# Transformer block on eight cores: an attention opening in another order, and a shift that is added on VectorE

## The chip, the cores and the metric

The kernel runs on the 8 cores of one Trainium2 chip, as one program on each core, without any exchange between them. A core has five engines with queues of their own: TensorE (PE; its weight loads are shown apart, as PEld), VectorE (DVE), ScalarE (ACT), GpSimd (POOL) and SyncE (SP), which here only starts transfers. Engines wait for one another by semaphores. The metric is the device time of the slowest core in microseconds (us), the median over runs. "Tile" means 128 tokens.

## The reference

```python
def reference(x, W, w1, b1, w2, b2, wr, br):      # x: 2 x 1024 x 128
    x = x + 0.5 * ffn(layernorm(x))
    x = x + attention(layernorm(x))
    x = x + 0.5 * ffn(layernorm(x))
    return x

def layernorm(x):  return (x - mean(x)) / sqrt(var(x) + 1e-05)

def ffn(x):                                       # 4 experts, hidden width 512, top 2
    logits = x @ wr + br
    vals, idx = top_k(logits, 2);  gates = softmax(vals)
    h = gelu(x @ w1[e] + b1[e])                   # for each expert e
    y = h @ w2[e] + b2[e]
    c = gelu(b1) @ w2 + b2;  c_sum = sum of c over experts
    return sum over the two taken of gate * (y - c[idx] + c_sum)

def attention(x):
    probs = softmax(x @ x.T / sqrt(128))
    mask = probs < 0.01
    casimir = broadcast(sum(probs where mask)) @ W.T
    kept = (probs where not mask) / (its sum + 1e-09)
    return kept @ x + 0.01 * casimir
```

## The kernel before

A core has one batch of 1024 tokens, its own 256 first: tiles 0 and 1 are its own, tiles 2 to 7 the rest. It computes the first FFN for all 1024 tokens (every core of a batch does that again, so that nothing is exchanged), the attention of its own 256 queries over the 1024 keys, and the second FFN for its own 256 tokens.

The first FFN is cut into 32 units (`UNITS`, of two hidden tiles by 256 tokens or one by 512), the second into units 32 to 39; units of one expert and one chunk of tokens form a share (`SHARES`, 0 to 8 in the first FFN, 9 to 12 in the second). For each unit TensorE computes h (`up`: the products `xT_hi*w_hi`, `xT_hi*w_lo`, `xT_lo*w_hi` of rounded high parts and low rests), ScalarE the gelu, ScalarE and VectorE the split of h into high and low (`h_hi`, `h_lo`), and TensorE three units later (`LAG`) the second product (`down`). "Direct" units multiply h whole. Up to share 6 the result y stands with the features in the partitions; VectorE multiplies it, with `y_shift` added, by the gates (`gate`), sums are added on GpSimd or VectorE, and `back` transposes the sum to rows, which `residual` adds to X. From share 7 on y comes in rows (`by_rows`): `shift_rows` writes `y_shift`, spread over all tokens by a transposing matmul, into the bank, `rows_down` adds the products, and `residual_by_rows` multiplies by the row's gate and adds to X. `y_shift` is, per expert, c_sum less what b1 alone gives.

The norms go in four steps: `norm_stats` and `norm_var` on VectorE (statistics, aggregate, then an instruction that adds epsilon to the variance), `rstd` on GpSimd (power of -0.5), `normalise` on VectorE. The attention takes the keys in three parts (`PARTS`): tiles 0 to 3 (part 0), 4 and 5 (part 1), 6 and 7 (`END`). TensorE transposes a normalised part (`normed_T`), ScalarE copies it (`aT`), TensorE computes the scores of query tile q (`scores(c, q)`), ScalarE their exponentials with row sums (`exp`), VectorE the threshold (`threshold(q)`, which needs all three sums) and the kept values (`keep(q, i)`, in pieces of 256, 256, 512 for q = 0 and 512, 512 for q = 1), TensorE transposes these (`kept_T`), ScalarE copies (`keptT`), TensorE multiplies by the keys (`attend`). VectorE then takes the sums, the vacuum term and the residual, tile by tile, and the norm of the second FFN.

No planner is at work: each engine's program is one list written by hand, with semaphore counts, and what stands in a list waits for what stands ahead of it. SyncE and ScalarE start the loads: x0, w1_first0, x1, b1, w1_first1 and so on, in blocks of one array `data`; ScalarE's part is

```python
load_w1_first(0)
act.dma_start(b1_col[:], block_of("b1")).then_inc(b1_in, 16)
load_w1_first(1)
act.dma_start(const_in[:], block_of("consts")).then_inc(consts_in, 16)
```

Of the kernel before, what the change touches and what calls it, by code (L numbers as in the profile page):

```python
# [6 lines left out]
F32R = mybir.dt.float32r  # L7
# [17 lines left out]
BLOCKS = [("x0", 256), ("w1_first0", 256), ("x1", 256), ("b1", 16), ("w1_first1", 256), ("w1_1", 512), ("w2_0", 512),  # L25
# [9 lines left out]
def build(nc, data, out):  # L35
# [87 lines left out]
    with ExitStack() as ctx:  # L123
# [15 lines left out]
        w1_raw, w1_hi, w1_lo = sb("w1_raw", [P, E, H]), sb("w1_hi", [P, E, H], F32R), sb("w1_lo", [P, E, H], F32R)  # L139
# [4 lines left out]
        b1_col = sb("b1_col", [P, K])  # L144
# [4 lines left out]
        neg_half = sb("neg_half", [P, NT])  # L149
        before = sb("before", [P, E, E])  # L150
        c_exp, c_sum, y_shift = sb("c_exp", [P, E]), sb("c_sum", [P, 1]), sb("y_shift", [P, E])
# [10 lines left out]
        class Norm:  # L162

            def __init__(self, kind):
                self.stats = sb(f"{kind}_stats", [P, NT, 6])
                self.mean_var = sb(f"{kind}_mean_var", [P, NT, 2])
                self.var_eps = sb(f"{kind}_var_eps", [P, NT])
# [3 lines left out]
                self.eps_done = sem(f"{kind}_eps_done")  # L171
                self.rstd_done = sem(f"{kind}_rstd_done")
                self.y_done = sem(f"{kind}_normed_done")
# [32 lines left out]
        b1_in, consts_in = sem("b1_in"), sem("consts_in")  # L206
# [3 lines left out]
            sem(n) for n in ("zeroed", "ident_done", "before_done", "ones_done", "warm_zero"))  # L210
        wr_zero, wr_hi_done, wr_done = sem("wr_zero"), sem("wr_hi_done"), sem("wr_done")
# [6 lines left out]
            sem(n) for n in ("xT_ps", "own_xT_done", "xT_hi_done", "xT_lo_done", "logit_ps"))  # L218
        router, tanh_done = sem("router"), sem("tanh_done")
# [9 lines left out]
        keptT_ps, keptT_done, att_ps_done, att_small, att_vac, att_out = (  # L229
            sem(n) for n in ("keptT_ps", "keptT_done", "att_ps_done", "att_small", "att_vac", "att_out"))  # L230
# [39 lines left out]
        assert END_UNITS == [FFN1_UNITS - 2, FFN1_UNITS - 1]  # L270
# [3 lines left out]
        def part_of(part, transposed):  # L274

            first, n = X_PARTS[part]
            return transposed[:, first * P:(first + n) * P]

# [25 lines left out]
        SCORE_ORDER = [(0, q) for q in range(OT)] + [(c, q) for q in range(OT) for c in range(1, NPART)]  # L304

        def scored(c, q):

            return SCORE_ORDER.index((c, q)) + 1

# [18 lines left out]
        def _(sp):  # L328
# [5 lines left out]
            def load_w1(e):  # L334
                sp.dma_start(w1_raw[:, e, :], block_of(f"w1_{e}")).then_inc(w1_in[e], 16)
# [29 lines left out]
        def _(pe):  # L365
# [29 lines left out]
            def own_ups(t):  # L395
# [4 lines left out]
                for u in range(FFN1_UNITS, FFN1_UNITS + OWN_EARLY):  # L400
# [3 lines left out]
                    for i, k in enumerate(ks):  # L404
                        cols = slice((k % HT) * P, (k % HT + 1) * P)
                        last = mm(h_ps[:, u % NBUF, i * n + t * P:i * n + (t + 1) * P], w1_raw[:, e, cols],  # L406
# [3 lines left out]
            def shift_rows(share):  # L410

                _, e, _, n, _ = SHARES[share]
                pe.wait_ge(gated, share - YBUF + 1 + (share == LAST_SHARE))
                pe.wait_ge(c_step, 3)
                if share == LAST_ROW_SHARE:
                    pe.wait_ge(h_gelu, FFN1_UNITS)
                for t in range(n // P):
                    mm(rows_ps(share, t), y_shift[:, e:e + 1].to_broadcast([P, P]), ident[:],
                       start=(t == 0 or share in (LAST_ROW_SHARE, LAST_SHARE)), stop=False, is_transpose=True)

            def rows_down(u, tiles):

                _, _, ks, _, n, share = UNITS[u]
                for t in tiles:
                    for i, k in enumerate(ks):
                        last = mm(rows_ps(share, t), h_full[:, u % NBUF, i * n + t * P:i * n + (t + 1) * P], w2_raw[:, k, :],  # L426
                                  start=False,
# [8 lines left out]
            def down(u):  # L436
# [3 lines left out]
                if by_rows(share):  # L440
                    if first:
                        shift_rows(share)
# [59 lines left out]
            def back(count, C):  # L502

                if count == BACK_FIRST:
                    pe.wait_ge(y_sum_done, ADDS_OF_FIRST)
                    pe.wait_ge(c_step, 3)
# [19 lines left out]
            def normed_T(c):  # L526
# [5 lines left out]
                for t in range(n):  # L532
                    pe.wait_ge(att_norm.y_done, first + t + 1)
# [3 lines left out]
            def scores(c, q):  # L537

                pe.wait_ge(aT_done, c + 1)
                if c < END:  # L540
                    pe.wait_ge(h_gelu, FFN1_UNITS - NBUF + OT * q + c + 1)
                mm(scores_at(c, q), aT[:, q * P:(q + 1) * P], aT[:, keys(c)], start=True, stop=True).then_inc(score_ps, 1)
# [35 lines left out]
            for u in range(END_UNITS[0]):  # L578
# [8 lines left out]
                if u == 9:  # L587
                    b1_shares()
                if u == 26:
                    back(BACK_FIRST, 0)  # L590
                down(u)


            back(BACK_BASE, 1)
            shift_rows(LAST_ROW_SHARE)
# [9 lines left out]
            W_row_sums()  # L605
            normed_T(END)
            for c, q in SCORE_ORDER[OT:]:
                scores(c, q)
# [14 lines left out]
            shift_rows(OWN_SHARE)  # L623
# [15 lines left out]
        def _(act):  # L639
# [12 lines left out]
            def gelu(u):  # L652
                _, _, ks, _, n, _ = UNITS[u]
                b = u % NBUF
                act.wait_ge(h_up, u + 1)
                wait(act, h_used, u - NBUF + 1)
# [38 lines left out]
            def w1_first_hi(half):  # L695
# [3 lines left out]
                copy(w1_hi[:, 0, cols], w1_raw[:, 0, cols]).then_inc(w1_hi_done, 1)  # L699

            def w1_split_hi(e):
                act.wait_ge(w1_in[e], 16)
                copy(w1_hi[:, e, :], w1_raw[:, e, :]).then_inc(w1_hi_done, 1)
# [19 lines left out]
            def load_w1_first(half):  # L723

                cols = slice(half * H // 2, (half + 1) * H // 2)
                act.dma_start(w1_raw[:, 0, cols], block_of(f"w1_first{half}")).then_inc(w1_first_in[half], 16)

            load_w1_first(0)
            act.dma_start(b1_col[:], block_of("b1")).then_inc(b1_in, 16)
# [3 lines left out]
            w1_first_hi(0)  # L733
            x_hi(0)
            w1_first_hi(1)
            x_hi(1)
            act.wait_ge(b1_in, 16)
# [532 lines left out]
```

## Time and profile before

| | |
|---|---|
| runs, us | 95.16, 93.47, 93.92 |
| median, us | 93.92 |
| profiled execution, us | 93.13 |
| its span on the slowest core (core 2), us | 91.3 |
| spans of the eight cores, us | 90.3 to 91.3 |
| granted TensorE clock, mean of each core | 0.998 to 1.000 of full speed |
| busy: PE, DVE, ACT, POOL | 85.1, 62.7, 57.3, 20.8 us |

The span goes from the first to the last instruction of a core; the time of an execution is longer by what lies around it, here 1.83 us. A busy TensorE isn't the same as a limit: the chain, which is followed back from the last instruction to what released it, tells which engine the end waited for in each stretch, and the timeline with its releasers in brackets tells why an engine stood idle. All rows below are of core 2.

### The profile page before, as it was taken

To read this page: it belongs to the slowest core of one execution; us is meant where nothing else is said; L and a number is where in the kernel's file an instruction comes from. 1 tells how busy PE (TensorE), PEld (TensorE's weight loads), DVE (VectorE), ACT (ScalarE), POOL (GpSimd) and SP (SyncE) were. 2 spreads that over 40 slices of the span, in tenths; PEclk is the share of its full clock that TensorE was granted. 3 is DMA by queue.
4 is the path that set the end of the run, shared out by engine and by line. 5 is a ranking of instruction groups with operands and counts; after the bars stand their busy time and mean duration, and the time that the engine had idled before them with its cause. 6 is when DMAs were issued, how large, how long until landed. Compare 5 with 4: busy or idle time off the path is not lost.

```text
span 91.3 us, 1545 instructions; the slowest of 8 cores (90.3 to 91.3 us)
## 1 busy us (share of the span) xinstructions
PE 85.1 (93%) x497; PEld 71.3 (78%) x497; DVE 62.7 (69%) x210; ACT 57.3 (63%) x123; POOL 20.8 (23%) x33
## 2 busy tenths in 40 slices
PE   3999999979999999999999999997979989999990
PEld 3756898846868888888888999972649969999980
DVE  2185549987979997979987979879299662620141
ACT  0614998655789668687696747527765776974300
POOL 5033370560000096655050004044000220000000
PEclk9999999999999999999999999999999999999999
DMA  1989930000920003910000000000000000000001
GB/s 40 210 186 297 304 143 4 0 11 18 344 104 0 0 11 111 305 43 0 0 0 7 0 0 0 0 0 4 0 0 7 0 0 0 0 0 7 0 0 57
DMA packets 2863, 5.05 MB, mean 55 GB/s; under 512 B 680, under 2 KB 1576, under 8 KB 2600
## 3 DMA queue, kind: packets, MB, share of 16 engines
q1 hardware_dynamic: 2136, 4.56, 16.2%
q10 hardware_dynamic: 720, 0.41, 1.9%
q8 instruction: 4, 0.07, 0.3%
q14 instruction: 3, 0.02, 0.1%
HBM read 4.80 MB, written 0.16 MB: 54 GB/s over the span
## 4 chain that ended last, share of the span: by engine, by line
PE 79%; DMA 7%; DVE 6%; issue 2%; ACT 1%; ACTq 1%; DVEq 0%
PE y_ps L426 10%; PE h_ps L389 9%; PE h_ps L392 9%; PE h_ps L386 9%; DMA w_raw<-data 7%; PE y_ps L465 6%; PE y_ps L462 6%; PE y_ps L467 6%; PE y_ps L466 6%; PE h_ps L406 3%; PE y_ps L559 2%; PE prep_ps L559 2%; PE h_ps L549 2%; DVE X L1026 2%; DVE att_stats L855 1%
## 5 line engine op out<-in xcount | busy, mean ns | idle before, releaser
L975 DVE TENSOR_TENSOR h_lo<-h_ps,h_hi 128x512 fp32r<-128x512 f32 x22 | 15.1, 686 | 3.1 <-ACT h_ps L664 2.8
L660 ACT ACTIVATE h_hi<-h_ps,b_col 128x512 fp32r<-128x512 f32 x17 | 11.7, 689 | 7.3 <-PE h_ps L392 6.6
L664 ACT ACTIVATE h_full<-h_ps,b_col 128x256 f32<-128x256 f32 (+1 forms) x28 | 12.2, 496 | 5.2 <-PE h_ps L392 5.2
L386 PE MATMUL h_ps<-xT_hi,w_hi 128*128 128x512 f32 (+1 forms) x40 | 15.4, 385 | 0.0
L664 ACT ACTIVATE h_ps<-h_ps,b_col 128x512 f32<-128x512 f32 x22 | 14.4, 656 | 0.8 <-PE h_ps L392 0.8
L389 PE MATMUL h_ps<-xT_hi,w_lo 128*128 128x512 f32 (+1 forms) x40 | 14.0, 350 | 0.1
L392 PE MATMUL h_ps<-xT_lo,w_hi 128*128 128x512 f32 (+1 forms) x40 | 14.1, 352 | 0.0
L426 PE MATMUL y_ps<-w_raw,h_full 128*128 128x128 f32 x88 | 11.3, 275 | 0.0
L426 PEld LDWEIGHTS y_ps<-w_raw,h_full 128*128 128x128 f32 x88 | 10.5, 191 | 0.0
L465 PE MATMUL y_ps<-h_hi,w_lo 128*128 128x512 f32 x22 | 8.9, 407 | 0.6 <-issue 0.6
L386 PEld LDWEIGHTS h_ps<-xT_hi,w_hi 128*128 128x128 f32 x40 | 7.5, 188 | 2.1 <-issue 0.5
L389 PEld LDWEIGHTS h_ps<-xT_hi,w_lo 128*128 128x128 f32 x40 | 7.5, 188 | 1.8 <-issue 0.5
L467 PE MATMUL y_ps<-h_hi,w_hi 128*128 128x512 f32 x22 | 8.7, 394 | 0.0
L466 PE MATMUL y_ps<-h_lo,w_hi 128*128 128x512 f32 x22 | 8.7, 393 | 0.0
L392 PEld LDWEIGHTS h_ps<-xT_lo,w_hi 128*128 128x128 f32 x40 | 7.5, 188 | 1.2 <-DVE xT_lo L879 0.2
L1026 DVE SCALAR_TENSOR_TENSOR X<-y_ps,row_gates,X 128x128 f32<-128x128 f32 x11 | 3.5, 347 | 7.2 <-PE y_ps L426 7.1
L796 POOL TENSOR_TENSOR w_lo<-w_raw,w_hi 128x512 fp32r<-128x512 f32 x3 | 3.9, 1297 | 16.1 <-DVE y_sum L989 12.3
L814 POOL TENSOR_TENSOR ffn_rstd<-ffn_var_eps,neg_half 128x2 f32<-128x2 f32 (+2 forms) x5 | 3.6, 724 | 15.1 <-DVE ffn_var_eps L864 15.1
L566 PE MATMUL h_ps<-warm 128*128 128x512 f32 x13 | 5.6, 601 | 1.5 <-DVE warm L1110 1.5
L462 PE MATMUL y_ps<-h_full,w_raw 128*128 128x256 f32 (+1 forms) x20 | 6.1, 421 | 0.0
L814 POOL TENSOR_TENSOR att_rstd<-att_var_eps,neg_half 128x1 f32<-128x1 f32 (+2 forms) x4 | 3.0, 750 | 13.6 <-DVE att_var_eps L864 13.6
L801 POOL TENSOR_TENSOR w_lo<-w_raw,w_hi 128x512 fp32r<-128x512 f32 x4 | 5.1, 1295 | 3.8 <-DVE tanh_in L941 3.5
(151 smaller groups left out, 163.2 us busy)
## 6 DMA issues: line engine op xcount, KB each, us to landing
gate_all<-gate_dram SPq DMA_DIRECT2D x2, 1024.0 KB, 6.1
w_raw<-data SPq DMA_DIRECT2D x7, 256.0 KB, 7.8
X<-data SPq DMA_DIRECT2D x2, 128.0 KB, 3.5
w_raw<-data ACTq DMA_DIRECT2D x2, 128.0 KB, 5.3
X<-data SPq DMA_DIRECT2D x1, 256.0 KB, 8.6
const_in<-data ACTq DMA_DIRECT2D x1, 70.0 KB, 7.7
y<-X ACTq DMA_DIRECT2D x1, 64.0 KB, 1.6
y<-X SPq DMA_DIRECT2D x1, 64.0 KB, 1.6
```

The source lines that it names most:

```text
L386: mm(ps, hi, hi_x, start=True, stop=False)
L389: mm(ps, lo, hi_x, start=False, stop=False)
L392: last = mm(ps, hi, lo_x, start=False, stop=True)
L426: last = mm(rows_ps(share, t), h_full[:, u % NBUF, i * n + t * P:i * n + (t + 1) * P], w2_raw[:, k, :], start=False, stop=(k % HT == HT - ...
L462: last = mm(ps, w2_raw[:, k, :], h_full[:, b, cols], start=start, stop=stop)
L465: mm(ps, w2_lo[:, k, :], hi, start=start, stop=False)
L466: mm(ps, w2_hi[:, k, :], lo, start=False, stop=False)
L467: last = mm(ps, w2_hi[:, k, :], hi, start=False, stop=stop)
L660: nc.scalar.activation(h_hi[:, b, cols], h_ps[:, b, cols], ACT.Gelu, bias=b1_col[:, k:k + 1])
L664: last = nc.scalar.activation(full[:, b, cols], h_ps[:, b, cols], ACT.Gelu, bias=b1_col[:, k:k + 1])
L814: gp.tensor_tensor(norm.rstd[:, t], norm.var_eps[:, t], neg_half[:, t], ALU.pow).then_inc(norm.rstd_done, 1)
L975: ve.tensor_tensor(h_lo[:, b, :], h_ps[:, b, :], h_hi[:, b, :], ALU.subtract).then_inc(h_lo_done, 1)
```

## The change

Seven edits come together.

1. b1 is stored behind the second half of the first expert's w1; one load brings both, and ScalarE starts three loads in place of four. `w1_first_hi(1)` (ScalarE) and `w1_first_lo(1)` (VectorE) move ahead of the split of the first tokens.
2. The statistics of a row get a third, empty group whose variance term is epsilon times the width, so the aggregate gives variance plus epsilon; the instruction that added epsilon goes, in every norm. VectorE writes that group with four memsets at the start.
3. `shift_rows` goes. `shift_broadcast` transposes `y_shift` once for the four experts at unit 12 (TensorE), ScalarE copies it to `shift_all`, and VectorE adds shift times gate to X: four `add_shift` for tiles 4 to 7 at units 18, 19, 21 and 22, eight for the own tiles ahead of share 9's residual.
4. Keys 4 and 5 are normalised by ScalarE (scale and bias of an Identity), the bias being computed by VectorE in `shift_of_norm`.
5. The transposition of the base sum, `back(BACK_BASE, 1)`, stands ahead of the last tile of share 7's rows, and VectorE's residual of it ahead of that share's.
6. Scores come part by part, (1,0), (1,1), (END,0), (END,1), where (1,0), (END,0), (1,1), (END,1) stood; the exponentials and copies of ScalarE and the threshold, kept pieces and sums of VectorE stand in a new order, the sums separately for each query tile.
7. Some waits that other waits already imply are gone.

The core of the diff:

```diff
-            act.dma_start(b1_col[:], block_of("b1")).then_inc(b1_in, 16)
             load_w1_first(1)
...
             w1_first_hi(0)
+            w1_first_hi(1)
             x_hi(0)
-            w1_first_hi(1)
...
-                dve.wait_ge(norm.var_done, part)
-                tiles = slice(first, first + n)
-                ve.tensor_scalar(norm.var_eps[:, tiles], norm.mean_var[:, tiles, 1], LN_EPS, None,
-                                 ALU.add).then_inc(norm.eps_done, 1)
...
-            def shift_rows(share):
...
-                for t in range(n // P):
-                    mm(rows_ps(share, t), y_shift[:, e:e + 1].to_broadcast([P, P]), ident[:],
-                       start=(t == 0 or share in (LAST_ROW_SHARE, LAST_SHARE)), stop=False, is_transpose=True)
+            def shift_broadcast():
+                pe.wait_ge(c_step, 3)
+                for e in range(E):
+                    last = mm(prep_ps[:, e * P:(e + 1) * P], y_shift[:, e:e + 1].to_broadcast([P, P]), ident[:],
+                              start=True, stop=True, is_transpose=True)
+                last.then_inc(shift_ps, 1)
...
+                if u == 12:
+                    act.wait_ge(shift_ps, 1)
+                    copy(shift_all[:].rearrange("p e d -> p (e d)"), prep_ps[:]).then_inc(shift_done, 1)
...
+            def add_shift(e, tile, row, count):
+                if count == 1:
+                    dve.wait_ge(shift_done, 1)
+                wait(dve, shift_added, count - (OT if tile < OT else NT))
+                xt = X[:, tile, :]
+                ve.scalar_tensor_tensor(out=xt, in0=shift_all[:, e, :], scalar=row_gates[:, row, e:e + 1], in1=xt,
+                                        op0=ALU.mult, op1=ALU.add).then_inc(shift_added, 1)
...
+            def shift_of_norm():
+                dve.wait_ge(att_norm.rstd_done, 2)
+                first, n = PARTS[1]
+                ve.scalar_tensor_tensor(out=neg_mean_rstd[:], in0=att_norm.mean_var[:, first:first + n, 0], scalar=-1.0,
+                                        in1=att_norm.rstd[:, first:first + n], op0=ALU.mult, op1=ALU.mult).then_inc(nmr_done, 1)
...
+            def normalise_part1():
+                act.wait_ge(nmr_done, 1)
+                first, n = PARTS[1]
+                for t in range(first, first + n):
+                    nc.scalar.activation(aN[:, t, :], X[:, t, :], ACT.Identity, bias=neg_mean_rstd[:, t - first:t - first + 1],
+                                         scale=att_norm.rstd[:, t:t + 1]).then_inc(part1_done, 1)
...
-        SCORE_ORDER = [(0, q) for q in range(OT)] + [(c, q) for q in range(OT) for c in range(1, NPART)]
+        SCORE_ORDER = [(c, q) for c in range(NPART) for q in range(OT)]
+        EXP_ORDER = [(0, 0), (0, 1), (1, 0), (END, 0), (1, 1), (END, 1)]
...
+            dve.wait_ge(row_gates_done, 2)
+            for e in range(E):
+                for t in range(OT):
+                    add_shift(e, t, t, GT + OT * e + t + 1)
             for share in range(OWN_SHARE, len(SHARES)):
                 residual_by_rows(share)
```

On ScalarE, from the last gelu of the first FFN to the last kept piece (`aT` is a transposed part of the keys, `expS` the exponentials, `keptT` a transposed kept piece), there stood before:

```order
L645 ACT_TABLE_LOAD
L645 ACTIVATE exp_warm<-ones 128x1
L641 ACTIVATE aT<-prep_ps 128x512
L715 ACTIVATE expS,Z_part<-h_ps 128x512 x2
L641 ACTIVATE aT<-y_ps 128x256 x2
L715 ACTIVATE expS,Z_part<-h_ps 128x256
L715 ACTIVATE expS,Z_part<-y_ps 128x256
L715 ACTIVATE expS,Z_part<-h_ps 128x256
L715 ACTIVATE expS,Z_part<-prep_ps 128x256
L641 ACTIVATE keptT<-h_ps 128x256 x2
L641 ACTIVATE keptT<-h_ps 128x512 x2
```

and on the same engine, at the same place, there stands now:

```order
L673 ACTIVATE aT<-prep_ps 128x512
L746 ACTIVATE aN<-X,neg_mean_rstd,att_rstd 128x128 x2
L755 ACTIVATE expS,Z_part<-h_ps 128x512
L673 ACTIVATE aT<-y_ps 128x256
L755 ACTIVATE expS,Z_part<-h_ps 128x512
L673 ACTIVATE aT<-y_ps 128x256
L755 ACTIVATE expS,Z_part<-h_ps 128x256
L755 ACTIVATE expS,Z_part<-y_ps 128x256
L755 ACTIVATE expS,Z_part<-h_ps 128x256
L673 ACTIVATE keptT<-h_ps 128x256
L755 ACTIVATE expS,Z_part<-prep_ps 128x256
L673 ACTIVATE keptT<-h_ps 128x256
```

The copies of the key parts stand between the exponentials, two normalisations have come in, and the last exponential (from `prep_ps`: part `END`, query tile 1) stands behind the first copy of a kept piece.

On VectorE, from the thresholds to the vacuum terms (`Z` are row sums, `kept` the kept values, `den` and `vac` the sums that the residual needs), there stood before:

```order
L1064 TENSOR_SCALAR Z_thresh<-Z_part,Z_early 128x1
L1071 SCALAR_TENSOR_TENSOR kept,kept_part<-expS,Z_thresh 128x512 x3
L1077 TENSOR_TENSOR Z<-Z_part,Z_early 128x2
L1080 TENSOR_REDUCE kept_sum<-kept_part 128x1 x2
L1083 RECIPROCAL inv_Z<-Z 128x2
L1085 SCALAR_TENSOR_TENSOR den<-Z,kept_sum 128x2
L1087 TENSOR_TENSOR vac<-Z,kept_sum 128x2
L1089 TENSOR_TENSOR vac_share<-vac,inv_Z 128x2
L1090 RECIPROCAL inv_den<-den 128x2
L1095 SCALAR_TENSOR_TENSOR X<-w_sum_all,vac_share,X 128x128 x2
```

and on VectorE there stands now, from the second threshold on:

```order
L1124 TENSOR_SCALAR Z_thresh<-Z_part,Z_early 128x1
L1138 TENSOR_TENSOR Z<-Z_part,Z_early 128x1
L1140 RECIPROCAL inv_Z<-Z 128x1
L1131 SCALAR_TENSOR_TENSOR kept,kept_part<-expS,Z_thresh 128x512
L1146 TENSOR_REDUCE kept_sum<-kept_part 128x1
L1148 TENSOR_TENSOR vac<-Z,kept_sum 128x1
L1149 SCALAR_TENSOR_TENSOR den<-Z,kept_sum 128x1
L1152 TENSOR_TENSOR vac_share<-vac,inv_Z 128x1
L1154 RECIPROCAL inv_den<-den 128x1
L1159 SCALAR_TENSOR_TENSOR X<-w_sum_all,vac_share,X 128x128
L1131 SCALAR_TENSOR_TENSOR kept,kept_part<-expS,Z_thresh 128x512
```

The second threshold has moved behind the last kept piece of query tile 0, and the sums and the vacuum term of that tile stand ahead of the last kept piece of tile 1.

## Rows read from the trace of the kernel before

**Rows 1.** The page: the span, and the chain's shares by engine.

```profile
span 91.3 us, 1545 instructions; the slowest of 8 cores (90.3 to 91.3 us)
PE 79%; DMA 7%; DVE 6%; issue 2%; ACT 1%; ACTq 1%; DVEq 0%
```

**Rows 2.** Timeline, opening: start and duration (us), engine, line, operation [idle before <-releaser].

```profile
1.19 0.46 ACTq L729 DMA_DIRECT2D b_col<-data  x1
...
7.11 0.39 ACT L641 ACTIVATE xT_hi<-prep_ps 128x256 fp32r<-128x256 f32 x1 [2.10 <-PE prep_ps L478]
...
9.39 0.19 PEld L389 LDWEIGHTS h_ps<-xT_hi,w_lo 128*128 128x128 f32 x1 [0.27 <-DVE w_lo L885]
...
10.72 1.29 POOL L796 TENSOR_TENSOR w_lo<-w_raw,w_hi 128x512 fp32r<-128x512 f32 x1 [2.88 <-ACT w_hi L641]
```

**Rows 3.** The chain's pieces in order of time: start, duration, what.

```profile
1.67 6.77 DMA w_raw<-data
...
19.19 0.56 issue
```

**Rows 4.** DMA issues: queue, count, KB each, median us to landing.

```profile
X<-data SPq DMA_DIRECT2D x2, 128.0 KB, 3.5
...
b_col<-data ACTq DMA_DIRECT2D x1, 8.0 KB, 3.8
```

**Rows 5.** Timeline, opening, chunk 1's norm, the router, w2's low parts.

```profile
12.40 0.17 DVE L864 TENSOR_SCALAR ffn_var_eps<-ffn_mean_var 128x4 f32<-128x4 f32 x1
...
12.65 1.01 POOL L814 TENSOR_TENSOR ffn_rstd<-ffn_var_eps,neg_half 128x4 f32<-128x4 f32 x1 [0.64 <-DVE ffn_var_eps L864]
...
17.12 2.53 POOL L801 TENSOR_TENSOR w_lo<-w_raw,w_hi 128x512 fp32r<-128x512 f32 x2 [3.46 <-DVE tanh_in L941]
...
17.56 0.89 DVE L950 SCALAR_TENSOR_TENSOR gates<-tanh_out,taken 128x16 f32<-128x16 f32 x1
```

**Rows 6.** Timeline, units of the first FFN.

```profile
45.67 1.30 POOL L809 TENSOR_TENSOR y_sum<-y_sum,y_gated 128x512 f32<-128x512 f32 x1 [2.25 <-DVE y_gated L989]
...
48.40 0.69 DVE L975 TENSOR_TENSOR h_lo<-h_ps,h_hi 128x512 fp32r<-128x512 f32 x1 [0.69 <-ACT h_ps L664]
...
51.34 0.39 PE L466 MATMUL y_ps<-h_lo,w_hi 128*128 128x512 f32 x1
```

**Rows 7.** Timeline, attention opening, to the first threshold.

```profile
60.30 0.70 POOL L814 TENSOR_TENSOR att_rstd<-att_var_eps,neg_half 128x2 f32<-128x2 f32 x1 [3.97 <-DVE att_var_eps L864]
...
60.62 1.94 PE L542 MATMUL h_ps<-aT 128*128 128x512 f32 x4
...
63.12 0.49 PE L534 MATMUL y_ps<-ident,aN 128*128 128x128 f32 x2 [0.56 <-DVE aN L870]
...
65.50 0.38 ACT L715 ACTIVATE expS<-y_ps 128x256 f32<-128x256 f32 x1 [0.20 <-PE y_ps L542]
...
66.08 0.21 DVE L1064 TENSOR_SCALAR Z_thresh<-Z_part,Z_early 128x1 f32<-128x1 f32 x1 [0.59 <-ACT expS L715]
```

**Rows 8.** Timeline, kept scores, second threshold to the transposes of the last piece.

```profile
67.22 0.21 DVE L1064 TENSOR_SCALAR Z_thresh<-Z_part,Z_early 128x1 f32<-128x1 f32 x1
...
67.35 0.86 ACT L641 ACTIVATE keptT<-h_ps 128x256 f32<-128x256 f32 x2 [0.51 <-PE h_ps L549]
...
68.01 0.75 DVE L1071 SCALAR_TENSOR_TENSOR kept<-expS,Z_thresh 128x512 f32<-128x512 f32 x1
...
69.47 0.22 DVE L1080 TENSOR_REDUCE kept_sum<-kept_part 128x1 f32<-128x3 f32 x2
...
70.40 0.61 DVE L1095 SCALAR_TENSOR_TENSOR X<-w_sum_all,vac_share,X 128x128 f32<-128x128 f32 x2
...
70.62 0.60 PE L549 MATMUL y_ps<-ident,kept 128*128 128x128 f32 x4
```

**Rows 9.** Timeline, second FFN: a residual by rows and share 10's shift transposes.

```profile
80.88 0.61 DVE L1026 SCALAR_TENSOR_TENSOR X<-y_ps,row_gates,X 128x128 f32<-128x128 f32 x2 [1.03 <-PE y_ps L426]
...
81.28 0.23 PEld L418 LDWEIGHTS y_ps<-ident,y_shift 128*128 128x128 f32 x2
```

More of the change, by code:

```diff
@@ L441, in down @@
                     if first:
-                        shift_rows(share)
+                        rows_bank_free(share)
                     pe.wait_ge(h_gelu, u + 1)
@@ L588, in _ @@
                     b1_shares()
+                if u == 12:
+                    shift_broadcast()
                 if u == 26:
                     back(BACK_FIRST, 0)
-                down(u)
+                if u < BACK_UNIT:
+                    down(u)
+            pe.wait_ge(h_gelu, BACK_UNIT + 1)
+            rows_down(BACK_UNIT, range(OT - 1))
             back(BACK_BASE, 1)
-            shift_rows(LAST_ROW_SHARE)
+            rows_down(BACK_UNIT, range(OT - 1, OT))
+            rows_bank_free(LAST_ROW_SHARE)
             pe.wait_ge(h_gelu, FFN1_UNITS)
@@ L605, in _ @@
             W_row_sums()
+            for q in range(OT):
+                scores(1, q)
             normed_T(END)
-            for c, q in SCORE_ORDER[OT:]:
-                scores(c, q)
+            for q in range(OT):
+                scores(END, q)
             kept_T(0, 0)
@@ L622, in _ @@
             x_T(OWN_PART + 1)
[L623 removed]
+            rows_bank_free(OWN_SHARE)
             for u in OWN_FIRST:
@@ L759, in _ @@
                     tanh(1)
+                if u == 12:
+                    act.wait_ge(shift_ps, 1)
+                    copy(shift_all[:].rearrange("p e d -> p (e d)"), prep_ps[:]).then_inc(shift_done, 1)
             load_exp_table()
             aT_copy(0)
[L763 to L764 removed]
+            normalise_part1()
+            exp(0, 0)
             aT_copy(1)
+            exp(0, 1)
             aT_copy(END)
[L767 to L771 removed]
+            exp(1, 0)
+            exp(END, 0)
+            exp(1, 1)
+            keptT_copy(0, 0)
+            exp(END, 1)
+            for i in range(1, len(PIECES[0])):
+                keptT_copy(0, i)
+            for i in range(len(PIECES[1])):
+                keptT_copy(1, i)
             load_gelu_table()
@@ L854, in norm_stats, with norm_var @@
                 for t in range(first, first + n):
-                    ve.bn_stats(norm.stats[:, t, :], X[:, t, :]).then_inc(norm.stats_done, 1)
-            def norm_var(norm, part, first, n, tiles_before):
+                    ve.bn_stats(norm.stats[:, t, 0:6], X[:, t, :]).then_inc(norm.stats_done, 1)
+            def norm_var(norm, first, n, tiles_before):
                 for i in range(n):
@@ L1192, in _ @@
                 norm_stats(att_norm, tile, 1)
-                norm_var(att_norm, c + 1, tile, 1, tile)
-            for c in range(1, len(ATT_NORMS)):
+                if t == 0:
+                    shift_of_norm()
+                norm_var(att_norm, tile, 1, tile)
+            for c in range(2, len(ATT_NORMS)):
                 normalise(att_norm, aN, c + 1, *ATT_NORMS[c])
@@ L1197, in _ @@
             early_sum(0)
-            for q in range(OT):
-                if q == 0:
-                    threshold(0)
-                for i in range(len(PIECES[q])):
-                    keep(q, i)
-                    if q == 0 and i == 0:
-                        early_sum(1)
-                    if q == 0 and i == 1:
-                        threshold(1)
-            attention_sums()
-            for q in range(OT):
-                attention_vacuum(q)
+            threshold(0)
+            keep(0, 0)
+            keep(0, 1)
+            early_sum(1)
+            keep(0, 2)
+            threshold(1)
+            full_sum(0)
+            keep(1, 0)
+            kept_sums(0)
+            attention_vacuum(0)
+            keep(1, 1)
             attention_out(0)
             own_norm_start(0)
+            full_sum(1)
+            kept_sums(1)
+            attention_vacuum(1)
             normalise(ffn_norm, ffn_normed, OWN_PART + 1, 0, 1)
```

178 lines of the change are left out of this document (97 added, 81 removed).

## The prediction

> **What bounds the kernel now.** I read the page's chain first, since it says which engine's time is worth anything: 79% of the 91.3 us span stands on TensorE, the rest in small pieces of DMA, VectorE and issue [rows 1]. Its longest pieces off TensorE are in the opening: 6.77 us for the second half of the first expert's weights, and 0.56 at 19.19 where TensorE waits [rows 3]. Then I walked TensorE's timeline behind 9.39 us for idle stretches over 0.3 us: that one, 0.56 before 63.12, where it waits for normalised keys [rows 7], and two shorter ones behind the scores; no others. So what leaves TensorE's queue counts in full where the queue is packed, and what leaves VectorE or ScalarE counts only if it ends one of these holes sooner.
>
> Each part below is reckoned on the clock of the trace before, as if it alone had changed.
>
> **Opening, the load.** The merged load takes the second place on ScalarE's queue, where b1 was issued at 1.19 [rows 2]. When it lands, L, is the first unknown. From below: b1, 8 KB from that very place, needed 3.8 us, and the loads of x, 128 KB, 3.5 at the median [rows 4], so L is 5.0 at the least. From above: w1_first1 needs 6.77 now [rows 3]; added to 1.19 that is 7.96. I take 5.3, near the rows of the same place or the same size. ScalarE now rounds this half (about 0.43, as a copy of that width at 67.35 [rows 8]) before it copies the first transposed tokens, so that copy, at 7.11 [rows 2], is held up only if L is above 6.65. With 5.3 it isn't, and TensorE's matmul at 9.39, which waited 0.27 for VectorE's low part of that half [rows 2], loses its wait. The gain is eaten at 19.19 [rows 3]: that stall ends when GpSimd has made two low parts of w2, at 17.12 + 2.53 = 19.65 [rows 5], however early TensorE comes.
>
> **Opening, the epsilon.** What moves this stall is the instruction at 12.40. It stands between VectorE's aggregates and GpSimd's power at 12.65 [rows 5]; without it the power, the tokens of chunk 1, the router and GpSimd's 17.12 come about 0.21 earlier (0.17 and a part of the semaphore's step). Term **-0.21**; bounds -0.25 (12.65 less 12.40) and 0, if VectorE isn't what 17.12 waits for. The empty third group costs four memsets while VectorE waits for its first tokens, and aggregates over 9 values in place of 6, which I cost at nothing: as many instructions as before, of a length that the start of an instruction dominates.
>
> **Middle.** shift_broadcast puts four transposes on TensorE at unit 12, where it is packed. A pair of such transposes takes 0.23 (81.28 [rows 9]), so four cost **+0.43**. ScalarE's copy of 128x512 (below twice the 0.43 of half its width [rows 8]) and four additions on VectorE, of some 0.3 each (0.61 for two of that shape [rows 9]), lie beside TensorE. Their cover: the low part of 48.40 ends at 49.09 and the matmul that needs it comes at 51.34 [rows 6], 2.25 to spare. Without it they would cost 1.2.
>
> GpSimd can take part of this cover. At 17.56 VectorE's small product, two inputs in SBUF, took 0.89 while GpSimd's 17.12 ran [rows 5]; the epsilon, also small, took 0.17. The additions have two inputs in SBUF as well, and GpSimd adds gated sums for 1.30 at 45.67 [rows 6]. One of the four may so last 1.3 longer, still inside 2.25. The Trainium skill, page "SBUF — State Buffer", section "SBUF: two separate sides", calls the pair of ports that VectorE and GpSimd share an exclusive lock: a VectorE operation with two inputs in SBUF and a GpSimd operation that reads SBUF keep each other out for a whole instruction. The 0.89 agrees; here the sum is the same with the rule or without, but behind the scores it makes the third rival.
>
> **Attention opening.** Two shift_rows (shares 7 and 8, two transposes each) leave TensorE: another 0.43, so scores(0,·) start at 60.19, not 60.62 [rows 7]. The two take 1.94, and the next instruction may enter some 0.15 before their modelled end, about 62.0. Keys 4 and 5 come from ScalarE by then, two operations between the copy of aT and the first exp. They need VectorE's shift_of_norm, which waits for GpSimd's power (0.70 from 60.30 on [rows 7]); queued behind that wait are the aggregate of tile 6 and all of tile 7. VectorE loses three epsilons and two normalisations, some 0.9, against this wait of about 0.3, so tile 7 is still ready before TensorE asks. The move of back(2) ahead of the second half of share 7's rows changes no count on TensorE and only lets VectorE start part 1 sooner.
>
> The hole before 63.12 is closed, but behind it stands a series: transposes of part 1 and ScalarE's copy (0.42 and 0.43, to 62.85), two scores of half the columns (0.45 each, somewhat under half of 0.97, to 63.75), transposes and copy of the last part (to 64.6), scores(END,0). Before, exp(END,0) came at 65.50, 0.74 after its scores, and threshold(0) 0.58 after it, at 66.08 [rows 7]. Now 65.34 and 65.92: of all the time that VectorE saves, **0.16** is left at threshold(0).
>
> **Kept scores.** Here the new order costs. exp(END,1) stands behind the copy of the first kept piece. That copy came 1.27 after threshold(0) (66.08 to 67.35 [rows 7, 8]), so now at 67.19; with its 0.43 and the 0.58 from an exp to its threshold, threshold(1) is at 68.20, before at 67.22 [rows 8]. After it full_sum(0) (some 0.25) and keep(1,0), at 68.57 rather than 68.01 [rows 8]. Then the sums of tile 0 and its vacuum term stand ahead of keep(1,1). For both tiles the reductions at 69.47 to the vacuum terms at 70.40 took 0.93 and the terms 0.61 [rows 8]; one tile, without the instructions already done, 0.6 and 0.3. So keep(1,1) starts at 68.57 + 0.67 + 0.9 = 70.14, ends 0.75 later, and its transposes start at 70.95; before they stood at 70.62 behind TensorE's own queue [rows 8]. The rest up to the second FFN hangs on them: about **+0.35**, the 0.16 already in it. Bounds: -0.16, if the small operations overlap as they don't in the rows, and +0.75, if the sums of tile 1 then also hold up the normalisation of tile 0.
>
> **Second FFN.** Eight transposes of shares 9 to 12 leave a TensorE that is packed: four pairs of 0.22, **-0.87**. VectorE gets eight additions ahead of share 9's residual: it is idle 1.03 before 80.88 [rows 9], the additions take 8 x 0.26 to 0.3, so that residual moves to 82.1 or 82.3. Its bank is wanted again at share 12, some 4 us later. Hidden, unless an addition takes over 0.6.
>
> **Sum.** -0.21 + 0.43 + 0.35 - 0.87 = -0.30. The profiled execution took 93.13 with a span of 91.3 [rows 1], so it becomes 92.83. It lies 0.79 under the median of the three runs, 93.92, against which the result will stand: 93.62, **93.6**.
>
> **Rivals.** *The load lands late* (slower than before). If it needs 6.77 from its new place too, L is 7.96. ScalarE waits for it with everything queued behind: the copy of 7.11 moves to 8.4, the first matmuls by 0.87, then the copy of the next tokens, the first activations and the rounding that releases GpSimd at 10.72 [rows 2]. GpSimd's power at 12.65 [rows 5] comes some 0.55 later in place of 0.21 earlier: 0.76 more, +0.46 in all, **94.4**. It begins at L = 6.65 and decides the sign from about 7.3 on. For it: 128 KB on this queue took 6.77. Against it: b1 and the loads of x. The Trainium skill, page "DMA: Bandwidth & Descriptors", section "Issuing engines are not separate DMA queues", says that starting transfers on several engines at once only saves the sequencer's time for starting them; literally, the earlier start is then worth the 0.48 between the two issues, and this rival is what follows. Chance 0.12.
>
> *The norm chain was the limit* (faster). If TensorE's series is shorter than I add it up, threshold(0) and all behind it gain VectorE's whole 0.87, 0.71 more than in the sum: -1.01, **92.9**. For it: the hole before 63.12 was put down to VectorE's keys [rows 7]. Against it: two copies of 0.43 and two half scores follow one another whatever VectorE does. Chance 0.22.
>
> *VectorE and GpSimd keep each other out.* The sums of tile 1 have two inputs in SBUF and stand where GpSimd takes the power for the norm of tile 0. Blocked as at 17.56 [rows 5], they end half a microsecond later, and behind them the normalisation for which the second FFN waits: +0.50, in all +0.20, **94.1**. It decides the sign from 0.30 on. Against it: the power then has one column, and VectorE's operations are as short. Chance 0.16.
>
> That shift and epsilon don't leave their places can't be: the instructions are gone from the program. That none of it shows is within the forecast, as every term is under 1%.
>
> **How the numbers follow.** The forecast has 0.50, with its bounds 93.1 to 94.0. The runs of before lie 1.7 apart, so 2% is about what a measurement of this kernel can tell from no change. The range reaches from the second rival with 0.9 more (the load's gain at 9.39 not eaten, the kept scores at their lower bound) to the first with the kept scores' upper bound: 92.0 to 94.8. Faster by over 2% is below 92.04, 0.13; slower above 95.8, two rivals at once, 0.05; within 2%, 0.82.
>
> **What would show it.** After the change: the merged load down near 5.3 and the first copy of tokens still at 7.1; the stall near 19.2 ending 0.21 sooner; with the first two terms added (+0.22), scores(0,·) near 60.4 and threshold(1) later than before, near 68.4; TensorE packed from share 9 on and 0.87 shorter there. I am wrong if the load lands above 6.65, if threshold(0) gains over 0.5, or if TensorE waits at share 12.

## The result and the profile after

Over 22 runs of each kernel the median went from 93.34 to 94.73 us; the ratio is 1.0118, with a 95% interval of 1.009 to 1.0145. By that ratio the change makes the kernel 1.1 us slower where I had forecast 0.3 us less. The time lies inside the 2% that I had called no change, and outside of what my sum allows (93.1 to 94.0): most of the steps that I reckoned one by one came near their values, and one that I did not have costs more than all of them together.

In the experiments the granted clock lay at 0.81 for long stretches on many cores, in the kernel before as well, and two of the 22 executions above (104.72 and 103.83 us) have mean clocks down to 0.82; so a ratio with an interval leaves out the executions in which one die ran slower than the other or the time lay well above the rest, and a bare pair of medians carries no verdict. Times are compared only with the kernel before in the same runs, and durations only where the clock is full.

The page of the changed kernel, of its slowest core (core 5), answers to [rows 1]:

```profile
span 93.9 us, 1487 instructions; the slowest of 8 cores (90.4 to 93.9 us)
...
PE 79%; issue 6%; DVE 5%; ACT 4%; POOL 2%; DVEq 0%; POOLq 0%
```

TensorE's share is what it was, issue has grown from 2 to 6%. The first surprise is in the view of the cores, span and mean granted clock:

```profile
core 0: 92.1 us, clock 0.981
core 1: 90.4 us, clock 0.998
...
core 4: 90.4 us, clock 1.000
core 5: 93.9 us, clock 0.982
...
core 7: 92.0 us, clock 1.000
```

Before, all eight lay between 90.3 and 91.3 at full clock. Now four of eight (0, 2, 3, 5) have a mean clock near 0.98 and spans of 92.1 to 93.9, and those with neither a low clock nor a late load (1, 4, 6) end at 90.4 to 90.6. Core 7, at full clock, is long for another reason, told below; the two longest cores, 5 and 3, have both. Where does the clock go? Windows of 1 us on core 0: length, TensorE's busy time (x instructions), granted clock, DMA share and rate.

```profile
64.00:65.00 1.00, 0.53 (x4) 1.00 0.00 0
65.00:66.00 1.00, 0.77 (x4) 1.00 0.00 0
66.00:67.00 1.00, 0.25 (x2) 1.00 0.00 0
67.00:68.00 1.00, 0.61 (x4) 0.73 0.00 0
68.00:69.00 1.00, 0.88 (x4) 0.50 0.00 0
69.00:70.00 1.00, 1.00 (x7) 0.50 0.09 25
70.00:71.00 1.00, 1.00 (x7) 0.57 0.00 0
71.00:72.00 1.00, 1.00 (x12) 1.00 0.00 0
```

From 64 to 68 TensorE is idle in one piece after another; at 67.5 the granted clock falls from 1.0 to 0.5, which is from 2.4 to 1.2 GHz, and stays there until nearly 71, while seven matmuls go through in a microsecond that holds twelve at full clock. Core 4 has the same holes, and doesn't fall:

```profile
64.00:65.00 1.00, 0.80 (x4) 1.00 0.00 0
65.00:66.00 1.00, 0.33 (x2) 1.00 0.00 0
66.00:67.00 1.00, 0.69 (x4) 1.00 0.00 0
67.00:68.00 1.00, 0.47 (x5) 1.00 0.00 0
68.00:69.00 1.00, 1.00 (x12) 1.00 0.11 25
```

The same stretch of core 4 as a timeline, which answers to [rows 7, 8]:

```profile
59.74 1.94 PE L566 MATMUL h_ps<-aT 128*128 128x512 f32 x4
...
62.38 1.13 PE L566 MATMUL h_ps<-aT 128*128 128x256 f32 x4 [0.25 <-ACT aT L673]
...
64.20 0.70 PE L566 MATMUL y_ps<-aT 128*128 128x256 f32 x2 [0.47 <-ACT aT L673]
...
65.51 0.21 DVE L1124 TENSOR_SCALAR Z_thresh<-Z_part,Z_early 128x1 f32<-128x1 f32 x1 [0.81 <-ACT expS L755]
...
66.31 0.84 PE L573 MATMUL h_ps<-ident,kept 128*128 128x128 f32 x4 [0.98 <-DVE kept L1131]
...
67.64 0.21 DVE L1124 TENSOR_SCALAR Z_thresh<-Z_part,Z_early 128x1 f32<-128x1 f32 x1 [0.24 <-ACT expS L755]
...
67.68 0.68 PE L583 MATMUL y_ps<-aN,keptT 128*128 128x128 f32 x4 [0.53 <-ACT expS L755]
...
70.51 0.66 PE L573 MATMUL y_ps<-ident,kept 128*128 128x128 f32 x4
...
71.78 0.54 POOL L861 TENSOR_TENSOR ffn_rstd<-ffn_mean_var,neg_half 128x1 f32<-128x1 f32 x1 [9.84 <-DVE ffn_mean_var L907]
...
72.47 0.35 DVE L1159 SCALAR_TENSOR_TENSOR X<-w_sum_all,vac_share,X 128x128 f32<-128x128 f32 x1
...
72.74 0.34 DVE L913 TENSOR_SCALAR ffn_normed<-X,ffn_mean_var,ffn_rstd 128x128 f32<-128x128 f32 x1
...
73.83 1.60 PE L424 MATMUL h_ps<-own_xT,w_in_sb 128*128 128x128 f32 x12 [0.37 <-ACT own_xT L673]
```

Read the brackets: four holes of 0.25, 0.47, 0.98 and 0.53 us on TensorE between the first scores and the attention output. Before, there were two, the 0.56 of [rows 7] and one of 0.55 ahead of the first kept piece; the 0.37 ahead of the second FFN stands in both kernels. The kernel before, core 2:

```profile
66.88 0.91 PE L549 MATMUL h_ps<-ident,kept 128*128 128x128 f32 x4 [0.55 <-DVE kept L1071]
...
73.76 1.60 PE L406 MATMUL h_ps<-own_xT,w_raw 128*128 128x128 f32 x12 [0.37 <-ACT own_xT L641]
```

From the first scores (59.74) to the second FFN (73.83) it is 14.09 us; before (60.62 to 73.76) it was 13.14, and 13.13 to 13.15 on all cores. On the cores that fall it is 15.3 to 15.7. This distance, which on cores that don't fall came out the same within 0.03 us in every profiled execution of a kernel, carries most of what follows.

The other late cores show on GpSimd and TensorE, here core 7, answering to [rows 3, 5]:

```profile
13.15 1.01 POOL L861 TENSOR_TENSOR ffn_rstd<-ffn_mean_var,neg_half 128x4 f32<-128x4 f32 x1 [1.84 <-DVE ffn_mean_var L907]
17.62 2.50 POOL L848 TENSOR_TENSOR w_lo<-w_raw,w_hi 128x512 fp32r<-128x512 f32 x2 [3.46 <-DVE tanh_in L991]
```

```profile
20.23 0.47 PE L484 MATMUL y_ps<-h_hi,w_lo 128*128 128x512 f32 x1 [1.59 <-issue]
```

The tokens of chunk 1 came late there (their statistics start at 11.90, on cores 3 and 5 at 11.58 and 12.24, on the other five near 10), so the router and GpSimd's low parts are late, and TensorE stalls 1.59. The merged load itself was early on core 5, where it landed 3.4 us after its issue (3.4 to 5.6 over the eight cores):

```profile
w_in_sb<-data ACTq DMA_DIRECT2D x1, 136.0 KB, 3.4
```

### The profile page after: what moved, and what is told of

Same layout as the page of the kernel before. It is cut to its first block, busy times and chain, and to the rows that moved or that the text cites. A ratio compares the mean times of both kernels' runs of the same rounds, so it can differ in the third digit from the quotient of the medians.

```text
span 93.9 us, 1487 instructions; the slowest of 8 cores (90.4 to 93.9 us)
## 1 busy us (share of the span) xinstructions
PE 84.9 (90%) x489; PEld 71.9 (77%) x489; DVE 64.9 (69%) x222; ACT 57.8 (61%) x126; POOL 20.6 (22%) x33
## 4 chain that ended last, share of the span: by engine, by line
PE 79%; issue 6%; DVE 5%; ACT 4%; POOL 2%; DVEq 0%; POOLq 0%
PE y_ps L445 11%; PE h_ps L404 8%; PE h_ps L410 8%; PE h_ps L407 8%; PE y_ps L484 6%; PE y_ps L486 5%; PE y_ps L485 5%; PE h_ps L590 5%; PE h_ps L424 3%; PE h_ps L566 3%; PE y_ps L583 3%; PE y_ps L481 3%; PE h_ps L573 2%; DVE ffn_normed L913 1%; POOL w_lo L843 1%
## 5 line engine op out<-in xcount | busy, mean ns | idle before, releaser
L692 ACT ACTIVATE h_hi<-h_ps,w_in_sb 128x512 fp32r<-128x512 f32 x17 | 11.7, 687 | 7.7 <-PE h_ps L410 7.6
L404 PE MATMUL h_ps<-xT_hi,w_hi 128*128 128x512 f32 (+1 forms) x40 | 15.5, 388 | 0.0
L696 ACT ACTIVATE h_full<-h_ps,w_in_sb 128x256 f32<-128x256 f32 (+1 forms) x28 | 12.3, 497 | 4.4 <-PE h_ps L410 4.4
L696 ACT ACTIVATE h_ps<-h_ps,w_in_sb 128x512 f32<-128x512 f32 x22 | 14.4, 656 | 0.8 <-PE h_ps L410 0.8
L445 PE MATMUL y_ps<-w_raw,h_full 128*128 128x128 f32 x88 | 11.2, 275 | 0.0
L861 POOL TENSOR_TENSOR ffn_rstd<-ffn_mean_var,neg_half 128x2 f32<-128x2 f32 (+2 forms) x5 | 3.7, 744 | 18.5 <-DVE ffn_mean_var L907 18.5
L843 POOL TENSOR_TENSOR w_lo<-w_in_sb,w_hi 128x512 fp32r<-128x512 f32 x3 | 3.9, 1286 | 16.8 <-DVE y_sum L1038 12.3
L484 PEld LDWEIGHTS y_ps<-h_hi,w_lo 128*128 128x128 f32 x22 | 4.1, 188 | 2.6 <-issue 2.0
L848 POOL TENSOR_TENSOR w_lo<-w_raw,w_hi 128x512 fp32r<-128x512 f32 x4 | 5.1, 1283 | 3.8 <-DVE tanh_in L991 3.5
```

Of the source, the lines that this page charges most:

```text
L404: mm(ps, hi, hi_x, start=True, stop=False)
L484: mm(ps, w2_lo[:, k, :], hi, start=start, stop=False)
L692: nc.scalar.activation(h_hi[:, b, cols], h_ps[:, b, cols], ACT.Gelu, bias=b1_col[:, k:k + 1])
L696: last = nc.scalar.activation(full[:, b, cols], h_ps[:, b, cols], ACT.Gelu, bias=b1_col[:, k:k + 1])
```

## The experiments

Three theories were set against each other. **Clock**: the new holes let the granted clock fall to 0.5 on some cores, and as the slowest of eight counts, nearly every run has one. **Order**: the new order costs its 0.95 us on every core, and the fall is of no weight. **Load**: the late chunk 1 makes the difference. Each profiled execution gives eight cores.

**The kernel before, again.**

> The kernel before once more, for the clock and span of each of its cores in several executions. Clock theory (the changed kernel is slower because TensorE's granted clock falls to 0.5 for some 3.4 us behind the holes in the kept stage, on about 4 cores in 10): here no core or almost none has a mean clock below 0.99, and the spans lie at 90.3 to 91.5. Load theory (tokens of chunk 1 land late on some cores, 1.6 us of stall at 20 us): here stalls of 0.2 to 0.6 only. Order theory (the new order of the kept stage costs 0.95 us on every core, nothing else): spans as in the profile, clock of no weight. Ratio 1.00 by all.

Ratio 1.002 (0.999 to 1.006). The distance is 13.13 to 13.15 on all eight cores, no fall to 0.5 in it, although these cores had 0.81 for some 13 to 28 us elsewhere. My expected clock of 0.99 was wrong for this chip, and the spans with it; the fall to 0.5 has to be looked for by its level, not by the mean.

**Holes filled.**

```diff
             normed_T(END)
+            fill(3, 0)
             for q in range(OT):
                 scores(END, q)
+            fill(7, 1)
             kept_T(0, 0)
             kept_T(0, 1)
+            fill(3, 1)
             attend(0, 0)
```

`fill(n, bank)` is n matmuls of 256 columns on zeros into a bank that nobody reads; three of the four holes are filled, the 0.25 stays. It ran twice, the second time beside the changed kernel:

> The changed kernel with 13 matmuls on zeros in three holes of TensorE: 3 ahead of the last scores, 7 ahead of the first transposed kept piece, 3 ahead of the first attention output, each about 0.12 us, none long enough to delay what follows. Their results are read by nobody. Clock theory: the fall of the clock goes away, no core below 0.99, cores near 90.4 to 91, median 92.8 to 93.1, ratio about 0.995 to the kernel before. Order theory: no change, 94.5, ratio 1.01, since the chain of waits is the same. Load theory: cores of 92 us at full clock stay, so 94.2, ratio 1.008.

> The changed kernel with 13 idle matmuls in three holes of TensorE, beside the changed kernel itself on the same chip. Clock theory: no core falls to 0.5, 14.09 us from the first scores to the second FFN on every core, and the median is 0.8 to 1.7 us below that of after_third. Rival (the earlier absence of falls was chance): medians within 0.3 of each other.

> The changed kernel beside fill_again and old_attention_long. Clock theory: 14.09 or 15.2 to 15.7 us from the first scores to the second FFN by core, 2 to 4 of 8 with the longer one; ratio to the kernel before 1.008 to 1.015. Rival (chance): as fill_again.

The first time it took 94.67 against 94.70. Then, on one chip: the changed kernel 95.90 us, ratio 1.0094 to the kernel before (1.002 to 1.017); filled 94.64, ratio 1.0004 (0.993 to 1.008). Sixteen cores of two profiled executions with the filling, none fell; 14.08 to 14.10 on all. Of the changed kernel 2 of 8 fell here, with 15.66. The hole ahead of the first kept piece in the filled kernel, core 0:

```profile
64.55 1.18 PE L595 MATMUL y_ps<-warm 128*128 128x256 f32 x7
65.89 0.85 PE L573 MATMUL h_ps<-ident,kept 128*128 128x128 f32 x4 [0.15 <-DVE kept L1139]
66.49 0.59 PE L595 MATMUL y_ps<-warm 128*128 128x256 f32 x3
```

0.98 has become 0.15 and not one useful instruction comes sooner. So by the medians the 0.9% that the change loses on this chip is the clock: the order theory, by which filling changes nothing, falls. The two intervals overlap; what makes it sure is the distance, 1.2 to 1.6 us more on each core that falls and no core that falls with the filling. The 0.95 us of the order is real all the same: it stands in the filled kernel too, where what the change saves elsewhere pays for it. The median is not 0.5% below the kernel before, as I had expected; without the fall the change gives nothing and costs nothing that these runs resolve.

**A hole in the kernel before.**

```diff
                 if q == 0:
                     threshold(0)
+                    ve.memset(idle[:], 0.0)          # 128x1024
```

> The kernel before with one memset of 128x1024 on VectorE behind the first threshold, about 1 us, whose result nobody reads: TensorE then waits some 1 us longer ahead of the first kept piece, and nothing else is changed. Clock theory: some cores, a third or more, fall to 0.5 behind the hole as in the changed kernel, and lose 1.2 to 1.6 us above the 1.0 of the memset; time 96.5 to 97.5 where the kernel before takes 94.7, ratio 1.02 to 1.03. Rival (the fall has to do with the new instructions, not with the hole): 14.1 us from the first scores to the second FFN on every core, ratio 1.01.

97.83 against 96.75 in the same runs, 1.1% by bare medians where I had expected 2 to 3. Cores 0 and 3 fell and have 15.52 and 15.49 us, the other six 13.97 to 13.99. Core 0:

```profile
66.00:67.00 1.00, 0.76 (x4) 1.00 0.00 0
67.00:68.00 1.00, 0.00 (x0) 1.00 0.00 0
68.00:69.00 1.00, 0.82 (x4) 1.00 0.00 0
69.00:70.00 1.00, 1.00 (x6) 0.69 0.07 16
70.00:71.00 1.00, 1.00 (x7) 0.50 0.00 0
71.00:72.00 1.00, 1.00 (x7) 0.50 0.00 0
```

None of the new instructions is there; a longer hole alone (1.39 us in place of 0.55) makes the clock fall, on two cores of eight rather than the third that I expected, and costs them 1.5 us beyond its own 0.84.

**The old order, with all other edits.**

```diff
-        SCORE_ORDER = [(c, q) for c in range(NPART) for q in range(OT)]
-        EXP_ORDER = [(0, 0), (0, 1), (1, 0), (END, 0), (1, 1), (END, 1)]
+        SCORE_ORDER = [(0, q) for q in range(OT)] + [(c, q) for q in range(OT) for c in range(1, NPART)]
+        EXP_ORDER = SCORE_ORDER
```

and with it ScalarE's copies and exponentials, VectorE's thresholds, kept pieces and sums as in the kernel before.

> The changed kernel with the order of the kernel before from the scores to the vacuum terms (scores, exponentials, kept pieces, sums), all else as changed. Clock theory and order theory: from the first scores to the first matmul of the second FFN 13.2 us instead of 14.1, no fall of the clock, cores near 89.6 to 90.5, median 92.0 to 92.6, ratio 0.985 to 0.99. Load theory: some cores still stall 1.6 us at 20 us, so 93.3 to 94, ratio 1.00 or above.

> The kernel old_attention again, with more rounds, for an interval: all edits but the order from the scores to the vacuum terms. By the spans so far (12.31 us from the first scores to the second FFN against 13.14, and 14.36 against 15.20 behind it) it is 1.4 to 1.7 us faster than the kernel before, ratio 0.982 to 0.987. Rival (part of the gain was the chip of that day): 0.99 to 1.00.

First 93.34 against 94.70, then 92.87 against 94.69: ratio 0.980 (0.975 to 0.985). It beats the kernel before by some 2%, and the changed kernel, 95.90 on the same chip, by 3.0 us: by the distances 1.78 of it is the order (14.09 less 12.31), and the rest is near what a fall takes. All sixteen cores have 12.30 to 12.32 us, where I had first expected 13.2, and none falls. Core 3 of the first:

```profile
59.86 1.94 PE L567 MATMUL h_ps<-aT 128*128 128x512 f32 x4
...
64.67 0.21 DVE L1119 TENSOR_SCALAR Z_thresh<-Z_part,Z_early 128x1 f32<-128x1 f32 x1 [0.35 <-ACT expS L754]
...
65.80 0.21 DVE L1119 TENSOR_SCALAR Z_thresh<-Z_part,Z_early 128x1 f32<-128x1 f32 x1
...
72.18 1.60 PE L425 MATMUL h_ps<-own_xT,w_in_sb 128*128 128x128 f32 x12 [0.37 <-ACT own_xT L672]
```

The threshold of tile 0 comes 4.81 after the first scores; 5.77 in the changed kernel, 5.46 before [rows 7]. So the other edits, of which those of the norm (no epsilon, ScalarE's keys) work here, are worth 0.65 there, and the order by parts takes 0.96 away.

**The order in three parts.** Scores by part with VectorE and the last exponential as of old:

```diff
-            keptT_copy(0, 0)
             exp(END, 1)
-            for i in range(1, len(PIECES[0])):
+            for i in range(len(PIECES[0])):
                 keptT_copy(0, i)
```

and VectorE's list as in old_attention.

> The changed kernel with the old order of everything on VectorE behind the scores, and the last exponential ahead of the first copied kept piece; the scores, the copies of the keys and the exponentials stay in the new order. If the order by parts costs what the threshold of query tile 0 lost (5.77 against 4.81 us from the first scores), the first scores stand 13.2 to 13.3 ahead of the second FFN: 0.96 more than the 12.31 of old_attention, 0.8 less than the changed kernel. Clock theory: the hole of 1 us ahead of the first kept piece is still there, so some cores fall to 0.5. Rival (the sums per tile and the swapped exponential do all of the harm): 12.3 and no fall.

13.28 on the seven cores that don't fall, 14.73 on core 2 that does: the hole of 0.98 is in this kernel. Its median is 95.49 against 96.75. VectorE's new sums alone, the rest of the order as of old:

> The changed kernel with the old order of scores, copies and exponentials on TensorE and ScalarE; VectorE keeps the new order with the sums of each query tile apart. If the sums of tile 0 ahead of the last kept piece and those of tile 1 ahead of the normalisation are what is left: 12.8 to 12.9 us from the first scores to the second FFN, 0.5 more than old_attention. Clock theory: TensorE's holes are those of the kernel before, so no core falls. Rival (order by parts does all the harm): 12.3.

12.69, a little under the expected 12.8 to 12.9, and no fall; 95.10 against 96.75. The swapped exponential undone, with the three lines of the diff above in the changed kernel:

> The changed kernel with the last exponential ahead of the first copied kept piece, one instruction moved on ScalarE, nothing else. The order by parts cost 0.97 us, the sums per tile 0.38, and 14.09 less 12.31 is 1.78, so 0.43 would be left for this one: 13.65 us from the first scores to the second FFN. Rival (the second threshold waits for the last piece of tile 0 on VectorE anyway, so the swap is hidden and the two other parts add up to more than their sum): 14.0. Clock theory: the hole ahead of the first kept piece is untouched, so some cores fall to 0.5 all the same.

13.66 on seven cores, 15.11 on core 3 that falls; 95.09 against 94.69, ratio 1.002 (0.995 to 1.009). The parts add up: 12.31 + 0.97 (scores by part) + 0.38 (sums per tile) + 0.43 (swap) = 14.09, what the changed kernel shows.

**b1 in a load of its own again.**

```diff
             load_w1_first(0)
+            act.dma_start(b1_col, block_of("b1")).then_inc(b1_in, 16)
             load_w1_first(1)
...
             w1_first_hi(0)
-            w1_first_hi(1)
             x_hi(0)
+            w1_first_hi(1)
             x_hi(1)
```

> The changed kernel with b1 in a load of its own in the second place, and the splits of the first weights in their old order; all else as changed. Clock theory: clock falls as often as in the changed kernel, median 94.2 to 94.8, ratio 1.008 to 1.015. Load theory: the cores with 92 us at full clock go, stall at 20 us below 0.6, and with them the median falls to 93.3, ratio 1.00. Order theory: as the changed kernel, 94.5.

96.39 against 94.70, ratio of the medians 1.018, above the 1.008 to 1.015 that I had expected; two cores fell (15.26 and 15.66 us), and chunk 1 was late on a third (statistics at 11.89). Splitting the load cures nothing: the load theory falls as the cause. That the merged load makes late tokens more frequent isn't shown: their statistics start later than 11.2 on 8 of 80 cores with the merged load and on 4 of 32 with b1 apart. The latest are 12.51 and 11.89.

**The changed kernel, again.**

> The changed kernel once more, to have it beside the others on one chip and to see more of its cores. Clock theory (TensorE's granted clock falls to 0.5 behind the new holes between the scores and the kept pieces): 14.09 us from the first scores to the first matmul of the second FFN on cores without the fall, 15.3 to 15.7 on those with it, and these are 3 or more of 8; in the kernel with filled holes (fill, above) none was, so this one is slower than that by 1 to 1.7. Load theory: the stall at 20 us is 1.6 on 3 of 8 cores again; chance theory: the late landing of chunk 1 comes in few executions of either kernel, so 0 or 1 core here.

97.72 against 96.75. Three of eight cores fell (15.26, 15.65, 15.28), the others have 14.08 to 14.10; no core stalls over 0.2 us at 20 us. With the first profile and after_third that is 9 of 24 cores with the fall. The slowest of eight cores decides, and nearly every execution has a fall: in the first 22 executions, without the two of over 100 us, 64 of 160 cores have the mean clock that one such fall leaves (0.980 to 0.982), at least one in each execution, and the slowest core is among them every time.

Over all profiled executions 15 of 56 cores fell where the longest hole of this stretch is 0.98 us or more, and 0 of 56 where it is 0.56 or less. Why one core falls and another with the same holes doesn't stays open.

## Why the prediction was wrong

**The step that failed** is in the term for the kept scores, +0.35 with +0.75 as its upper bound: that a hole on TensorE costs its length, and that what TensorE does behind it keeps its price. My sum let the new holes into the kept scores with their length and took every matmul behind them from rows at full clock. The runs showed that behind these holes the granted clock falls to 0.5 for about 3 us on 9 of 24 cores and takes another 1.2 to 1.6 us there. Measured by the distance, less the 0.43 by which the two shift_rows let the first scores start sooner, the term is +0.52 on cores that don't fall and +1.7 to +2.1 on those that do, and these decide. Filling the holes gives it back (1.0094 to 1.0004), a hole put into the kernel before brings it (15.5 against 13.98 us). None of my rivals had it. That the time still lies in my range is luck: the range's upper end belonged to the load that lands late, which is not what happened, and the kernel before has a median over all runs 0.6 below the one that I started from. The Trainium skill, page "TensorE: Matmul & The Clock Gate", section "HAM oscillation — how this bites in real kernels", tells of a kernel whose TensorE goes back to half its clock at every wait between two groups of matmuls; the fall to 1.2 GHz agrees with it, while the waits in the changed kernel are of at most 0.98 us, one behind another.

Point by point, on cores without the fall:

- *The load*: estimate L 5.3. It landed 3.4 to 5.6 behind its issue at 1.2 over the eight cores, so L is 4.6 to 6.8, with the middle near 5.2. Only core 0 lies above the 6.65 that I had named as a sign of being wrong; there the first copy of tokens, at 7.15, stands right behind the rounding of this half. The rival's 7.96 came on no core.
- *The epsilon*: on cores where chunk 1 is late in both kernels it is 8.54 us from its statistics to the first product with w2's low part before (11.21 to 19.75 on core 2), 8.33 now (11.90 to 20.23 on core 7): the -0.21. On cores where it is early, GpSimd's power follows a low part of the weights that GpSimd makes itself ([rows 2]), and from the end of that part to the same product it is 7.20 before (core 1) and 7.06 now (core 4): -0.14.
- *The middle*: TensorE lost 0.45 at shift_broadcast for 0.43 foreseen (on core 4 the unit ahead of it comes 0.82 sooner than before, the one behind it 0.37). From there to the end of the first FFN it lost another 0.15, in steps of 0.01 per unit, which I didn't foresee and can't explain.
- *The attention opening*: 5.73 from scores to threshold foreseen, 5.77 measured. The rival of the norm chain was wrong for this order and largely right for the old one, where 0.65 of its 0.87 come through (old_attention).
- *The kept scores*: the second threshold 2.28 behind the first, measured 2.13; the transposes of the last piece 10.76 behind the first scores, measured 10.77. The sums of tile 1 do hold up the normalisation, which GpSimd had ready at 72.32 and which starts at 72.74: this was my upper bound, not my value, and so 14.09 in place of 13.92.
- *The third rival* (ports): the additions took 345 ns each, twelve times, and no wait behind GpSimd shows in them or in the sums.
- *The second FFN*: -0.87 foreseen; from its first matmul to TensorE's end 15.20 before, 14.23 now, -0.97.

Opening (-0.14 to -0.21), middle (+0.60), the two shift_rows (-0.43), attention (+0.95) and end (-0.97) together leave -0.1 to 0 for my -0.30, which is what the filled kernel shows within its interval. The fall of the clock turns that into +1.1.

## What to carry to other kernels

Idle time of TensorE can have two prices: its length, and what the clock takes from the matmuls behind it. Where an order makes TensorE wait several times in a few microseconds, look at the granted clock of each core behind that place, in more than one execution, since behind the same holes 9 of 24 cores fell and 15 didn't; a mean over the span makes it look small (0.98), windows of 1 us show it. Judge edits that come together by the distance between two fixed instructions: here it showed that the other edits gave 2% and the new order of the attention, with the fall behind it, took all of it and more.

## What was not expected of the hardware

- The granted clock went to 0.5 behind holes of 0.25 to 1 us each, with matmuls in between, or behind one of 0.56 and one of 1.39, and came back some 3 us later, while TensorE worked on; of cores with the same holes some fell and others didn't.
- Thirteen matmuls on zeros, 2.4 us of modelled time, made no useful instruction later (14.08 to 14.10 us as without them), and with them no core of 16 fell.
- The time from issue to landing of a load on ScalarE's queue followed its place more than its size: 136 KB in second place 3.4 to 5.6 us over the cores, where 8 KB in that place had needed 3.0 to 4.1 and 128 KB in third place 6.77 [rows 3].
